# v of even and odd heads computed into the two halves of the output partitions and moved by ScalarE

### What does this kernel compute?

```python
# window attention on the group-normalised x (windows shifted by 4), added to x
qkv = (xw @ qkv_w.T + qkv_b).reshape(-1, N, 3, HEADS, HD).transpose(2, 0, 3, 1, 4)
q, k, v = (qkv[0], qkv[1], qkv[2])
attn = jnp.einsum('bhqd,bhkd->bhqk', q * SCALE, k)
attn = softmax(attn + bias + mask)
out = jnp.einsum('bhqk,bhkd->bhqd', attn, v).transpose(0, 2, 1, 3).reshape(-1, N, DIM)
out = out @ proj_w.T + proj_b
x = x + out
# then group norm and a 7x7 depthwise convolution whose taps are computed from the pooled x
x = x + conv(gn(x))
```

### What does the change do?

The v weights are loaded in two blocks of 48 columns, even heads and odd heads, and the padding of 32 zero columns goes. Each unit's v becomes 16 products (window by window, even and odd heads) of 64 x 48 in place of 4 of 128 x 128 (32 columns of them padding); the even heads land on partitions 0 to 63, the odd heads on 64 to 127. Two ScalarE copies of 64 x 384 replace four VectorE copies of 64 x 192. On ScalarE they stand after the second half's copy of the transposed probabilities, ahead of the squares and of the query copy.

```diff
-        CONST_DMAS = 17
+        CONST_DMAS = 19
...
+            def evac_v(ua, i):
+
+                act.wait_ge(s_vmm, ua + 1)
+                for a in range(2):
+                    src = ps_vy[N * a:N * (a + 1), 0:UW * VH].rearrange("k (w d) -> k w d", d=HD)
+                    dst = v[i][N * a:N * (a + 1), :, :].rearrange("k w (j a d) -> k (w j) a d", a=2, d=HD)
+                    last = nc.scalar.activation(dst[:, :, a, :], src, ACT.Copy)
+                last.then_inc(s_v, 1)
...
                         else:
+                            if not (last and k == KU - 1):
+                                evac_v(ua + 1, (k + 1) % 2)
                             if not (first and k == 0):
                                 square(b, r if k > 0 else r - 1, (k - 1) % KU)
...
-            def evac_v(ua, i, w):
-
-                dve.wait_ge(s_vmm, ua + 1)
-                for par in range(2):
-                    src = ps_vy[N * w:N * (w + 1), :].rearrange("k (p j a d) -> k p j a d", p=UP, a=2, d=HD)
-                    dst = v[i][N * par:N * (par + 1), :, :].rearrange("k (p w) (j a d) -> k p w j a d", w=2, a=2, d=HD)
-                    last = nc.vector.tensor_copy(dst[:, :, w, :, par, :], src[:, :, 0:PAIRS, par, :])
-                last.then_inc(s_v, 1)
...
-                        if h == 1 and not (last and k == KU - 1):
-                            evac_v(ua + 1, (k + 1) % 2, 0)
                         if left >= AHEAD - 1:
                             row_sum(i + AHEAD - 1, n + AHEAD - 1)
                             invert(i + AHEAD - 1, n + AHEAD - 1)
-                        if h == 1 and not (last and k == KU - 1):
-                            evac_v(ua + 1, (k + 1) % 2, 1)
...
-                for p in range(UP):
-                    last = mm(ps_vy[:, P * p:P * (p + 1)], xn[k][:, P * p:P * (p + 1)], wqkv[:, 2 * C:],
-                              start=True, stop=True)
+                for wi in range(UW):
+                    for a in range(2):
+                        last = mm(ps_vy[N * a:N * (a + 1), VH * wi:VH * (wi + 1)], xn[k][:, N * wi:N * (wi + 1)],
+                                  wqkv[:, 2 * C + VH * a:2 * C + VH * (a + 1)], start=True, stop=True)
                 last.then_inc(s_vmm, 1)
```

More of the change, by code:

```diff
@@ L30 @@
 AHEAD = 3
+VH = PAIRS * HD
 K = 7
@@ L95, in conv_preact_kernel @@
         rc = [sb(f"rc{i}", [P, GH]) for i in range(4)]
-        wqkv = sb("wqkv", [C, 2 * C + P])
+        wqkv = sb("wqkv", [C, 3 * C])
         wp = sb("wp", [C, C])
@@ L326, in _ @@
         def _(pool):
-            nc.gpsimd.memset(wqkv[:, 3 * C:], 0.0)
             nc.gpsimd.memset(ones[:], 1.0).then_inc(s_cleared, 1)
@@ L554, in sample @@
                             evac_q(UNITS * (b + 1) + i, i)
+                        if g == 11:
+                            evac_v(UNITS * (b + 1), 0)
                         if g in (13, 19):
@@ L582, in _ @@
             const(gm_w[:], gmat)
-            const(wqkv[:, 0:3 * C], qkv_wT)
+            const(wqkv[:, 0:2 * C], qkv_wT[:, 0:2 * C])
+            for a in range(2):
+                wv = qkv_wT[:, 2 * C:].rearrange("c (j a d) -> c j a d", a=2, d=HD)[:, :, a, :]
+                const(wqkv[:, 2 * C + VH * a:2 * C + VH * (a + 1)].rearrange("c (j d) -> c j d", d=HD), wv)
             for a in range(3):
@@ L601, in _ @@
             first_units(0)
+            act.wait_ge(s_cleared, 3)
             for i in range(2):
@@ L604, in _ @@
                 evac_k(i, i)
+                if i == 0:
+                    evac_v(0, 0)
             sample(0, False)
@@ L851, in _ @@
             dve.wait_ge(s_cleared, 3)
-            for w in range(2):
-                evac_v(0, 0, w)
             def sample(b, last):
@@ L869, in sample @@
                             assert link.steps() == N_GN
-                        if g == 12:
-                            for w in range(2):
-                                evac_v(UNITS * (b + 1), 0, w)
                 dve.wait_ge(s_kcol, b + 1)
@@ L940, in attend @@
                 if h == 0:
-                    pe.wait_ge(s_v, 2 * (ua + 1))
+                    pe.wait_ge(s_v, ua + 1)
                     wait_past(pe, s_ot, ua)
@@ L954, in project @@
                 pe.wait_ge(s_ot, ua + 1)
-                pe.wait_ge(s_v, 2 * (ua + (1 if last_unit else 2)))
+                pe.wait_ge(s_v, ua + (1 if last_unit else 2))
                 for c in range(UP):
```

### Where does the old version spend its time?

How to read it: one execution, slowest core, us unless ns; L and a number is a source line. 1 busy time by engine, 2 the same in 40 slices (tenths; PEclk the granted TensorE clock), 3 DMA queues, 4 the chain that set the end, 5 groups by cost and what they waited for, 6 DMA issues and landing times.

```text
span 1663.7 us, 49474 instructions
## 1 busy us (share of the span) xinstructions
PE 1512.5 (91%) x19768; PEld 1063.3 (64%) x19768; DVE 1310.6 (79%) x2409; ACT 1080.2 (65%) x1750; POOL 1025.1 (62%) x838
## 2 busy tenths in 40 slices
PE   0799999989999999998979999999999999999896
PEld 0376767665657777765556767677556777777555
DVE  4599999865579999996457999998547888888644
ACT  0477777753657787873456777776256787787424
POOL 1278888870058888883016888888103898888500
PEclk9999999999999999999989999999899999999999
DMA  9122222235442222333551233222435111111165
GB/s 229 27 67 69 58 63 58 59 84 111 112 130 65 59 58 62 89 77 71 108 172 40 60 75 89 63 61 68 90 92 171 41 40 39 39 39 29 44 136 177
DMA packets 94574, 134.03 MB, mean 81 GB/s; under 512 B 18200, under 2 KB 67576, under 8 KB 93560
## 3 DMA queue, kind: packets, MB, share of 16 engines
q1 hardware_dynamic: 82536, 100.11, 23.7%
q10 hardware_dynamic: 11920, 32.36, 8.6%
HBM read 78.02 MB, written 27.70 MB: 64 GB/s over the span
## 4 chain that ended last, share of the span: by engine, by line
PE 53%; DVE 13%; POOL 11%; issue 10%; SPq 4%; DMA 4%; ACT 3%; POOLq 0%; ACTq 0%; DVEq 0%
PE ps_t L936 7%; PE ps_s L923 6%; PE ps_t L965 5%; PE ps_o L949 5%; POOL area L337 5%; PE ps_qk L906 5%; DVE area L701 4%; PE ps_s L1028 4%; PE ps_vy L958 4%; PE ps_vy L959 4%; PE ps_vy L912 3%; PE ps_qk L902 3%; DVE sm L710 3%; POOL area L351 2%; PE ps_o L1028 2%
## 5 line engine op out<-in xcount | busy, mean ns | idle before, releaser
L337 POOL TENSOR_TENSOR area<-area,mx 128x768 f32<-128x768 f32 x256 | 376.7, 1472 | 248.4 <-DVE mx L706 248.2
L342 POOL TENSOR_TENSOR area<-area,rc 128x768 f32<-128x768 f32 x256 | 376.4, 1471 | 52.1 <-DVE rc L714 52.0
L436 ACT ACTIVATE area<-area 128x768 f32<-128x768 f32 x256 | 215.8, 843 | 188.8 <-POOL area L337 187.7
L701 DVE TENSOR_TENSOR area<-ps_s,bias 128x768 f32<-128x768 f32 x256 | 244.9, 956 | 93.4 <-PE ps_s L923 87.5
L706 DVE TENSOR_REDUCE mx<-area 128x12 f32<-128x768 f32 x256 | 244.0, 953 | 8.9
L710 DVE TENSOR_REDUCE sm<-area 128x12 f32<-128x768 f32 x256 | 242.5, 947 | 3.9
L440 ACT ACTIVATE area<-ps_t 128x768 f32<-128x768 f32 x256 | 203.3, 794 | 45.8 <-PE ps_t L936 45.7
L936 PE MATMUL ps_t<-idn,area 128*128 128x128 f32 x1536 | 222.8, 281 | 0.8
L949 PEld LDWEIGHTS ps_o<-area,v 128*32 128x32 f32 x6144 | 124.7, 110 | 131.8 <-ACT area L440 97.6
L958 PEld LDWEIGHTS ps_vy<-wp,area 96*128 96x128 f32 x1024 | 160.8, 191 | 72.5 <-issue 58.3
L958 PE MATMUL ps_vy<-wp,area 96*128 96x96 f32 x1024 | 198.1, 275 | 5.5 <-ACT area L447 3.1
(11 more groups left out here) (135 smaller groups left out, 2144.5 us busy)
## 6 DMA issues: line engine op xcount, KB each, us to landing
x<-x ACTq DMA_DIRECT2D x64, 408.0 KB, 7.4
out<-x SPq DMA_DIRECT2D x60, 384.0 KB, 4.9
area<-toep SPq DMA_DIRECT2D x176, 128.0 KB, 3.4
slab<-in_x SPq DMA_DIRECT2D x32, 576.0 KB, 4.6
chunk<-in_x SPq DMA_DIRECT2D x96, 192.0 KB, 4.7
slab<-in_x SPq DMA_DIRECT2D x32, 192.0 KB, 4.9
x<-in_x SPq DMA_DIRECT2D x4, 768.0 KB, 18.1
x<-in_x ACTq DMA_DIRECT2D x4, 768.0 KB, 19.0
```

The source lines that it names most:

```text
L337: nc.gpsimd.tensor_tensor(s[i % 4], s[i % 4], mx[i % 4][:].unsqueeze(2).broadcast_to([P, GH, N]), ALU.subtract).then_inc(s_sub, 1)
L342: nc.gpsimd.tensor_tensor(s[i % 4], s[i % 4], rc[i % 4][:].unsqueeze(2).broadcast_to([P, GH, N]), ALU.mult).then_inc(s_p, 1)
L436: nc.scalar.activation(s[i % 4], s[i % 4], ACT.Exp).then_inc(s_exp, 1)
L701: tt(s[i % 4].rearrange("p (e j a) k -> p e j (a k)", e=2, a=2), ps_s[:, :, 0:2 * P].rearrange("p j (e n) -> p e j n", e=2), term, ALU.add ...
```

### How fast was the old version?

| what | before |
|---|---|
| median of 3 runs | 1667.78 us (1663.07 to 1667.91) |
| profiled execution | 1665.52 us, span 1663.7 us |
| TensorE busy | 1512.5 us, 91% |
| VectorE busy | 1310.6 us, 79% |
| ScalarE busy | 1080.2 us, 65% |
| GpSimd busy | 1025.1 us, 62% |
| chain that ended last | PE 53%, DVE 13%, POOL 11%, issue 10% |

### What did the forecast say?

TensorE was taken to bound the window attention; 15 us from the v product plus 10 us from VectorE's relief less 5 us for ScalarE gave 20 us gained, so 1647 us, between 1612 and 1688 us.

### Faster or slower?

New time over old: 0.9958, so close to no change.

The changed kernel takes 1661.72 us (median of 20 runs, 1656.23 to 1665.03) against 1668.4 us before (median of 20). The ratio is 0.9958, with a 95% interval of 0.9945 to 0.9971: faster by 0.42%, about 7 us, where 20 us were forecast. The time lies inside the forecast range, but the gain is a third of the forecast one. Each trace is of one execution: 1665.52 us before, 1659.02 us after.

What follows compares the result with a forecast made beforehand.

Steps and rivals of the forecast that it cites:

- What bounds the kernel: In the window attention TensorE sets the pace, busy 173.5 of 180 us between 150 and 330 us.
- The v product: In each unit, 32 small passes at 27 to 34 ns replace 8 passes, saving 0.12 us, 15 us in all.
- The relief of VectorE: VectorE loses four copies a unit, 180.4 us in total, so TensorE idles less before the v product: 10 us back.
- ScalarE's cost: V copies, 0.94 us a unit, delay ScalarE's query copy, exponentials and copy ahead of the attention product: 5 us more waits.
- The slower outcome that was named: Loads and passes of the two halves don't overlap, v product about 1.5 us, 51 us lost, 1719 us; slower chance 0.23.

### Why was the prediction right in direction and wrong in size?

The main cause of the small gain: the change takes 22.8 us of idle time from TensorE (151.2 to 128.4 us of the span) and gives it 16.3 us more work (1512.5 to 1528.8 us busy), and the difference is the 6.5 us by which the profiled span fell. The added work lies where the query product follows the v product, 0.15 us at each of 117 places. The median went from 1668.4 to 1661.72 us, where 20 us were forecast.

- **What bounds the kernel: right in the main.** The forecast took TensorE as the pace of the attention. From 150 to 330 us it went from 173.5 to 178.2 us busy of 180. But it is not alone: with the query product of the changed kernel cut to 64 columns TensorE had 15.6 us less to do, and the kernel took only 7 us less (1654.39 us).
- **The v product, forecast to save 0.12 us a unit, 15 us in all: wrong, and the step that failed.** The forecast priced its 32 small passes at 27 to 34 ns each; they took 1.07 us, 33 ns each, at the dear end of that, against 1.09 us for the old eight passes, so almost nothing was saved. And it priced them alone. The query product comes next, and it grew from 0.86 to 1.03 us without being touched. Per unit the two went from 2.02 to 2.17 us, 17.6 us over 117 places, where a saving was forecast. With the new products alone, and v still copied by VectorE, the kernel took 1677.65 us, slower than before by 0.40 to 0.85%.
- **The reason is the width of neighbouring products, counted in weight columns.** A query product of 96 columns starts late behind v products of 64 columns, and not behind those of 128. With the query product cut to 64 columns the cost left the changed kernel (0.87 us) and appeared in the old one (1.00 us), which got slower with less to compute, 1675.95 us. Going between 64 columns and 96 or 128 costs 0.14 to 0.17 us here, and going from 128 to 96 costs nothing. The old order had no such change between the v and query products; the new one has one in each unit. By the Trainium skill, page "TensorEngine Tiling (Array Packing)", section "Key Properties", "Changing tiling mode (not just tile) drains the TensorE". These traces agree, if 96 and 128 columns are one mode and 64 another.
- **What that costs in time is less than the work that it adds.** With the old products kept and only the copies moved to ScalarE the kernel took 1657.19 us, 4.5 us less than the full change; with the cut query product it took 7.3 us less. By these two runs the change of width costs some 5 to 7 of the missing 13 us. How the rest divides between the saving on v that did not come and the next limit is not shown.
- **The relief of VectorE, forecast at 10 us, less 5 us for ScalarE: too small.** With the copies alone moved to ScalarE the gain was 12 us. In the full change, waits ahead of the v product fell by 11.0 us (14.9 to 3.9), as thought. But waits ahead of the product with v fell as well, from 22.0 to 9.1 us, where more were expected. Part of that is only TensorE coming later: with the new products alone they fell to 14.1 us. But with the copies alone moved they fell to 10.0 us, though ScalarE had more to do, so most of that lateness came from the loaded VectorE. Those waits are booked to ScalarE's copy of the transposed probabilities, yet at 26 of the 30 in the trace before ScalarE had just idled, 1.9 us and more, for GpSimd's subtraction. At 25 of these the subtraction stood behind a division by GpSimd that had waited for VectorE's reciprocals. GpSimd's idle time for the reciprocals fell from 52.1 to 3.1 us.
- **ScalarE's cost, forecast at 5 us: right in its load, wrong in its place.** The two copies took 0.97 us a unit (0.94 forecast), and ScalarE is busy 160.7 of 180 us. The waits that came are those of the key product for the query copy, from 1.7 to 6.8 us, and not those of the product with v.
- **The slower outcome that was named** (halves that don't overlap, 1.5 us a v product, 1719 us) did not come. The passes to the two halves overlap: in the trace they start 7 ns apart, and the next pair 58 ns after the one before. The loss of 0.15 us a unit lies not within the v product but at the seam behind it, which the forecast did not price.

### What carries over to other kernels?

Price a product together with the one behind it: a split into narrower products can cost nothing itself and still delay a neighbour of another width, here 0.15 us each time, so group products of like width, or count the changes in the order of issue before and after. Look in the trace before for a product of the same size behind neighbours of another width: the key product, 1.03 us behind the scores against 0.86 us for the query product, showed such a price. Look for a wait's cause one engine further back than the one that it is booked to. And when others are nearly as busy as the engine that sets the pace (with the cut query product ScalarE and GpSimd were busy 161 and 160 of 180 us), expect work taken from it to come back in part as waits: here 15.6 us less work bought 7 us.

### What did the runs show of the hardware that was not expected?

A query product, 96 weight columns and two passes of 512 moving columns, took 0.86 us behind v products of 128 weight columns, 1.03 us behind those of 64, 0.87 us when it had 64 weight columns as well, and 1.00 us when only it had 64. A key product of the same size took 1.03 us behind the scores, whose weights are 64 columns on 32 rows. Before the change the query weights began to load 0.27 us ahead of the recorded end of the v passes, after it 0.07 us (medians of 117 places). The Trainium skill, page "TensorE: Matmul & The Clock Gate", section "Architectural detail: the array is 16× 32×32, not 1× 128×128", says that the engine's queue can pull weight loads ahead of matmuls in flight. The trace before shows that, and the trace after shows nearly none of it at a change of width.
